# Delta rows of a chunked selective scan: three transfers by limb become three transfers by channel, and two projections change place with a product

## The chip, the cores and the metric

The program runs on one core of one Trainium2 chip. The metric is device time of one execution in microseconds. The core has a matrix engine (TensorE, PE in the profile; PEld is its weight load), a vector engine (VectorE, DVE), a scalar engine (ScalarE, ACT), a general engine (GpSimd, POOL) and a queue engine (SyncE, SP) that issues the DMAs. Each engine works through its own list of instructions in order and waits on semaphores that the others raise.

## The reference, cut to what matters

Three state-space layers run one after another over 64 sequences of 750, 375 and 187 steps; between layers neighbouring steps are averaged. A small recurrent layer and a mixture of experts follow.

```
dbc = einsum('ble,ce->blc', x, W_dbc)
delta, Bm, Cm = split(dbc, [1, 65])
delta = softplus(einsum('blr,er->ble', delta, W_dt) + b_dt)
dA  = exp(delta[..., None] * A)                      # A = -exp(A_log)
dBx = (delta * x)[..., None] * Bm[:, :, None, :]
h[t] = dA[t] * h[t-1] + dBx[t]
y = einsum('blen,bln->ble', h, Cm);   y + D * x
```

All of the change lies in the state-space part, in how delta reaches the product `delta * A`.

## The kernel before

A layer is cut into chunks of T = 5 time steps: 150, 75 and 38 chunks, 263 in all (`CHUNKS`). The program runs in periods, one chunk per period and one instruction list per engine. In period p:

- **POOL** (L339) multiplies the running state h of chunk p by dA, in ten slots: slot s is time step s // 2, half s % 2. Slot 0 waits until ACT has written all of dA of chunk p.
- **DVE** adds dBx to each slot (L396, from the PSUM tile psX). For odd slots it first multiplies psX by B (L392). POOL's slot s waits for the add of slot s - 2 (semaphore `s_h`). Between the slots DVE also makes delta of chunk p + 2: L418, L420 and L421 stand behind the add of slot 2 (`DL_SLOT`), a first remainder (L425, L426) behind slot 4 and a second (L430, L431) behind slot 5.
- **PE** goes through 24 steps. Step i starts with a product into psX if i is in `DX_STEPS` (L538 for even slots, L541 for odd ones; the entries 0, 2, 5, 7, ... belong to slots 1, 2, 3, 4, ...). Then `delta_broadcast` multiplies three (or two) channels of A with the rows of delta of chunk p + 1 (L598) into psD. Step 0 goes on with the projection C of chunk p (L557), step 2 with the projections of delta (L568) and of B (L569) for chunk p + 2, step 8 with a transpose (L572). At some steps the output product of the chunk before (L610) follows.
- **ACT** takes the exponential of each psD into dA of chunk p + 1 (L508, 24 times), copies C (L469) behind its first, and behind its third makes softplus of the projected delta (L477 to L486). At steps 9 and 12 it splits delta into bf16 limbs (L496 and L500). L496 waits for all earlier loads from the buffers that it writes over.
- **SP** issues, after the last remainder, the limbs of delta, B and the product to DRAM (`limbs_out`, L235 to L237), waits for the limbs of delta to land, and issues the three loads of `row` (L241); then the turned limbs (L243). In the period after it stores y (L267), loads the next input (L197, or L215 and L216 from layer 1 on) and loads `ub`, `ua` and `rdx` (`limbs_in`, L252 to L259).

`row[k]` holds, on 72 partitions, 3 limbs of delta times 3 limbs of A times 8 groups of 16 channels. The partition order was: limb of delta, copy, group. Each of the three loads brings one limb of delta to 24 partitions, all 16 channels of a group in one run of 5120 bytes, read three times from DRAM. PE waits for all three ahead of its first L598 of a chunk:

```python
if i == 0:
    pe.wait_ge(s_row[k], halves(c, c0) * ROWS)
```

`GROUPS` says which channels of a group step i reads: steps 0 to 3 read channels 0 to 2, steps 4 to 7 channels 3 to 5, 8 to 11 channels 6 to 8, and steps 12 to 23 channels 9 to 15.

Most periods run inside hardware loops with six periods in the body; at each turn of the loop the engines' lists start again.

Of the kernel before, what the change touches and what calls it, by code (L numbers as in the profile page):

```python
# [13 lines left out]
COLS = T * PAIRS  # L14
# [8 lines left out]
GROUPS = [(q, (0, 3, 6, 9, 12, 14)[m], (3, 3, 3, 3, 2, 2)[m]) for m in range(6) for q in range(4)]  # L23
STEPS = len(GROUPS)
LIMB9 = range(9)
YG = 4

C_STEP, Z_STEP, TR_STEP = 0, 2, 23
CZ_STEP, ZA_STEP, ZL_STEP, DT_STEP, P0_STEP, P1_STEP = 1, 3, 4, 8, 9, 12
DX_STEPS = (0, 2, 5, 7, 10, 12, 15, 17, 20)  # L30
Y_STEPS = (1, 4, 6, 9, 11, 14, 16, 19)
EV_STEPS = (5, 10, 15, 21)
DL_SLOT, R1_SLOT, P2_SLOT = 2, 4, 5
# [6 lines left out]
def ssm(nc, io):  # L40

    ctx = ExitStack()
    with ctx:
        def sb(name, shape, dt=FP32):
            return ctx.enter_context(nc.sbuf_tensor(name, shape, dt))
# [4 lines left out]
        def sem(name):  # L50
            return ctx.enter_context(nc.semaphore(name))
# [11 lines left out]
        row = [sb(f"row{k}", [128, 16, COLS], BF16) for k in range(2)]  # L63
# [14 lines left out]
        u3 = sb("u3", [T * 16, 2, 3, HALF], BF16)  # L78
        ysb = sb("ysb", [128, YG, T * HALF])
        yld = sb("yld", [YROWS, YT, 128])  # L80
# [4 lines left out]
        as3 = sb("as3", [HALF, 3, 3, HALF], BF16)  # L85
# [16 lines left out]
        ud = nc.dram_tensor("ud", [2, 3, 128, COLS], BF16, kind="Internal").ap()  # L102
        alz = nc.dram_tensor("alz", [3, 128 * HALF * 128], BF16, kind="Internal").ap()

        S = {n: sem(n) for n in (
            "s_const s_w0 s_w1 s_ea s_at s_as s_az s_ai s_al s_wb s_xq s_ud s_ux s_rdx0 s_rdx1 s_bt s_m s_dt s_q0 s_q1 s_q2 s_ua s_xt0 s_xt1 s_xt2 s_yl s_xp s_tr s_xo s_xs s_xin s_x1s s_zb s_za s_rz s_zl s_dl s_dd s_p0 "
            "s_r1 s_p1 s_p2 s_us s_row0 s_row1 s_um0 s_um1 s_cp s_cz s_db s_exp s_dxb s_u s_h s_c s_ev s_y").split()}
        s_row, s_um = [S["s_row0"], S["s_row1"]], [S["s_um0"], S["s_um1"]]
        s_rdx = [S["s_rdx0"], S["s_rdx1"]]
        s_xt = [S["s_xt0"], S["s_xt1"], S["s_xt2"]]  # L110
        block = ctx.enter_context(nc.Block())
        NCONST = 8 * 16
        ZEROED = 7
        ROWS = 3 * 16
        PRODUCTS = 10 * 16
        Z, B_, C_ = 0, 1, 2

# [31 lines left out]
        def wait(eng, s, value, least):  # L149

            if least > 0:
                eng.wait_ge(s, value)

        def snap(eng, v):

            return v if isinstance(v, int) else eng.snap(v)
# [5 lines left out]
        def halves(c, c0):  # L162

            return turn[0] * 3 + (c0 // 2 + 1)
# [6 lines left out]
        def _(sp):  # L171
# [9 lines left out]
            def expand_A(l):  # L181
                for c in LIMB9:
                    for b in range(2):
                        at0 = (8 * c + 4 * b) * HALF * 128 + 64 * b
                        dst = alz[l, at0:at0 + 4 * 80 * 128].rearrange("(q r n) -> q r n", q=4, n=128)[:, 0:16, 0:HALF]
                        sp.dma_start(dst, as3[:, l, c % 3, :]).then_inc(S["s_ai"], 16)

            def limbs_of_A(l):
                sp.wait_ge(S["s_ai"], 18 * 16 * (3 if l else 1))
# [40 lines left out]
            def limbs_out(c, c0):  # L230

                k, there = c0 % 2, snap(sp, c * 32 + 32)
                sp.wait_ge(S["s_p2"], c + 1)
                for f in range(2):
                    sp.dma_start(ud[k, :, :, 80 * f:80 * f + 80].rearrange("j n x -> n j x"), d3[:, f, :, :]).then_inc(S["s_ud"], 16)  # L235
                sp.dma_start(ubd[k].rearrange("l x n g -> n (l x) g"), d3[:, 3].rearrange("p l (x g) -> p (l x) g", x=4)).then_inc(S["s_us"], 16)
                sp.dma_start(ux[k].rearrange("l n x -> n l x"), d3[:, 2]).then_inc(S["s_ux"], 16)  # L237
                sp.wait_ge(S["s_ud"], there)
                for j in range(3):
                    src = ud[k, j].rearrange("(g e) x -> g (e x)", e=16).unsqueeze(0).broadcast_to([3, 8, 16 * COLS])  # L240
                    sp.dma_start(row[k][24 * j:24 * j + 24, :, :], src).then_inc(s_row[k], 16)  # L241
                sp.wait_ge(S["s_q2"], c + 1)
                sp.dma_start(uad[k].rearrange("b l x g e -> (x g) (b l) e"), u3[:].rearrange("r b l e -> r (b l) e")).then_inc(S["s_ua"], 16)  # L243

# [16 lines left out]
            def store_y(c, c0, l):  # L261

                at_t, there = [snap(sp, (c - FIRST[l]) * T + t) for t in range(T)], snap(sp, c * YG + YG)
                sp.wait_ge(S["s_ev"], there)
# [5 lines left out]
            def period(p, k, ls, p0):  # L270
# [33 lines left out]
                if l is not None:  # L304
                    limbs_out(c, c0)
                if p0 == 0:
                    expand_A(1)
                    expand_A(2)
# [127 lines left out]
        def _(act):  # L436
# [5 lines left out]
            def period(p, k, ls, p0):  # L442
                c, c0, l2 = p + 2, p0 + 2, ls[3]
# [4 lines left out]
                for i, (q, j, ne) in enumerate(GROUPS):  # L448
# [8 lines left out]
                    if i == 0 and ls[2] is not None:  # L457

                        wait(act, S["s_c"], (p - 1) * YG, (p0 - 1) * YG)
                        wait(act, S["s_u"], (p - 1) * SLOTS + 2, (p0 - 1) * SLOTS + 2)  # L460
                    if i == CZ_STEP and ls[1] is not None:

                        act.wait_ge(S["s_cp"], p + 1)
                        if p0 < 2:
                            act.wait_ge(S["s_w0"], ZEROED)
                        wait(act, S["s_c"], (p - 1) * YG, (p0 - 1) * YG)
                        for b in range(2):
# [19 lines left out]
                    if i == P0_STEP and l2 is not None:  # L487

                        act.wait_ge(S["s_dt"], c + 1)
                        if c0 > 0:  # L490
                            act.wait_ge(s_row[(c0 - 1) % 2], halves(c - 1, c0 - 1) * ROWS)
                            act.wait_ge(S["s_us"], c * 16)
                            act.wait_ge(S["s_ud"], c * 32)
                            act.wait_ge(S["s_ux"], c * 16)
                            act.wait_ge(S["s_ua"], c * 16)
                        nc.scalar.activation(d3[:, :, 0, :], limbs, ACT.Copy).then_inc(S["s_p0"], 1)  # L496
                        nc.scalar.activation(u3[:, :, 0, :], dx_limbs, ACT.Copy).then_inc(S["s_q0"], 1)
# [7 lines left out]
                    if ls[2] is not None:  # L505
                        act.wait_ge(S["s_db"], (p + 1) * STEPS + (i + 1))
                        e0 = 16 * q + j
# [4 lines left out]
            def evac(c, c0, g):  # L512
                act.wait_ge(S["s_c"], c * YG + (g + 1))
                if g == 0:
                    wait(act, S["s_y"], c * 80, c0)
                nc.scalar.activation(ysb[:, g, :], psC[:, 0:T * HALF], ACT.Copy).then_inc(S["s_ev"], 1)  # L516

            run(act, period)

        @block.tensor  # L520
        def _(pe):
# [4 lines left out]
            def products(c, c0, s):  # L526

                k, t, f = c0 % 2, s // 2, s % 2
                if s == 0:
                    pe.wait_ge(s_um[k], halves(c, c0) * PRODUCTS)  # L530
                if s == 1:
                    pe.wait_ge(s_rdx[k], halves(c, c0) * 16)
                wait(pe, S["s_h"], c * SLOTS + (s - 1), c0 * SLOTS + s - 1)
                for j in range(4):
                    if f == 0:
                        g = 4 * t + j
                        out = psX[:, s % 2, j // 2, :].rearrange("p (x f) -> p x f", x=4)[:, :, HALF * (j % 2):HALF * (j % 2) + HALF]
                        last = nc.tensor.matmul(out, ub[k][:, :, :, g].rearrange("p b n -> p (b n)"), ua[k][:, :, g, :], start=True, stop=True)  # L538
                    else:
                        one = rdx[k][:].rearrange("p e (x t a) -> p t e x a", x=4, t=T)[:, t]  # L540
                        last = nc.tensor.matmul(psX[:, s % 2, j // 2, 256 * (j % 2):256 * (j % 2) + 256], sel[:, j, :], one, start=True, stop=True)  # L541
                last.then_inc(S["s_dxb"], 1)

            def period(p, k, ls, p0):
                c, c0, l2 = p + 2, p0 + 2, ls[3]
                kx = c0 % 3
                for i in range(STEPS):
                    if i in DX_STEPS and ls[1] is not None:
                        products(p, p0, DX_STEPS.index(i) + 1)
                    if ls[2] is not None:  # L550
# [37 lines left out]

            def delta_broadcast(c, c0, i, l):
                (q, j, ne), k = GROUPS[i], c0 % 2  # L590
                if i == 0:
                    pe.wait_ge(s_row[k], halves(c, c0) * ROWS)
                    if c0 in FIRST:
                        pe.wait_ge(S["s_al"], 16 * (l + 1))
                if c0 > 0 or i >= 2:
                    pe.wait_ge(S["s_exp"], c * STEPS + (i - 1))
                for v in range(ne):
                    last = nc.tensor.matmul(psD[i % 2][:, v * COLS:(v + 1) * COLS], al[:, 16 * q + j + v, :], row[k][:, j + v, :], start=True, stop=True)  # L598
                last.then_inc(S["s_db"], 1)

            def y_matmul(c, c0, k, n):
# [4 lines left out]
                if h == 0:  # L606
                    wait(pe, S["s_ev"], c * YG + g, c0 * YG + g)
                czv = cz[c0 % 2][:].rearrange("p m h x -> p m (h x)")
# [582 lines left out]
def program(nc, io):  # L1191

    io["y2"] = nc.dram_tensor("y2", [CHUNKS[2] * T, PAIRS, 128], FP32, kind="Internal").ap()
    io["x2"] = nc.dram_tensor("x2", [CHUNKS[2], 128, COLS], FP32, kind="Internal").ap()
    ssm(nc, io)
    tail(nc, io)
# [62 lines left out]
```

## Time and profile before

| what | us |
|---|---|
| median of three runs (8094.93 to 8108.56) | 8097.52 |
| the profiled execution | 8083.83 |
| its span, first to last instruction | 8082.0 |

Busy shares over the span: PE 77%, POOL 76%, DVE 72%, ACT 59%. No engine is full, and the state-space part (the first 7040 us or so, where L339 and L598 run) repeats one pattern 263 times. So the page alone does not say what sets the time; one period has to be read in order of time, and the waits between engines have to be summed over many periods. The mean granted clock of TensorE is 0.854 of full speed.

### The profile page before, as it was taken

The page shows a single profiled execution, that of the slowest core. Times are in us where ns is not written, and L with a number is a line of the kernel's source. Part 1 is how long each engine was busy: PE and PEld are TensorE (multiplying, and loading weights), DVE is VectorE, ACT ScalarE, POOL GpSimd, SP SyncE. Part 2 cuts the span into 40 slices and gives each one's busy share as a digit, 9 for nine tenths or more (in the row PEclk, how much of TensorE's full clock was granted, in tenths as well). Part 3 has the DMA queues.
Part 4 walks back from the last instruction along what each step waited for, and adds up shares of the span by engine and source line. Part 5 has one row for each costly group of instructions (what it writes and reads, how often), then busy time and mean ns, then how long its engine had stood idle before and what let it go on. Part 6 is the DMA issues. An engine that isn't in the chain of part 4 may idle for free. (4 is left out here: it accounts for less than half of the span.)

```text
span 8082.0 us, 167874 instructions
## 1 busy us (share of the span) xinstructions
PE 6186.8 (77%) x49521; PEld 3618.1 (45%) x49521; DVE 5841.6 (72%) x7479; ACT 4780.4 (59%) x11257; POOL 6182.6 (76%) x2676
## 2 busy tenths in 40 slices
PE   5777777777777777777777777777777777769979
PEld 3444444444444444444444444444444444436645
DVE  5777777777777777777777777777777777743358
ACT  4666666666666666666666666666666666523322
POOL 5888988888888888888888888888888888800000
PEclk9888888888888888888888888888888888865569
DMA  2222222222222222222222222222232222210000
GB/s 84 50 50 49 51 49 49 50 49 50 49 49 51 49 49 50 50 49 50 62 62 61 61 62 61 61 61 62 61 73 61 61 60 62 47 35 0 0 2 15
DMA packets 1373122, 406.12 MB, mean 50 GB/s; under 512 B 1219954, under 2 KB 1308245, under 8 KB 1371494
## 3 DMA queue, kind: packets, MB, share of 16 engines
q1 hardware_dynamic: 1372261, 395.07, 21.5%
q8 instruction: 488, 8.00, 0.4%
q14 instruction: 373, 3.05, 0.1%
HBM read 273.33 MB, written 121.48 MB: 49 GB/s over the span
## 5 line engine op out<-in xcount | busy, mean ns | idle before, releaser
L339 POOL TENSOR_TENSOR h<-h 128x1024 f32<-128x1024 f32 x2624 | 6129.1, 2370 | 861.4 <-DVE h L396 776.9
L508 ACT ACTIVATE h<-psD 128x480 f32<-128x480 f32 (+1 forms) x6312 | 3491.0, 592 | 2098.7 <-PE psD L598 1978.5
L396 DVE TENSOR_TENSOR h<-h,psX 128x1024 f32<-128x1024 f32 x2630 | 3187.2, 1220 | 1103.4 <-POOL h L339 556.6
L598 PE MATMUL psD<-row,al 128*128 128x160 bf16 x16832 | 2114.1, 250 | 1268.2 <-ACT h L508 678.5
L598 PEld LDWEIGHTS psD<-row,al 128*128 128x128 bf16 x16832 | 1381.4, 105 | 1853.2 <-ACT h L508 1066.9
L610 PE MATMUL psC<-h,cz 128*32 128x320 f32 x16832 | 1714.6, 482 | 5.7 <-DVE h L396 4.0
L392 DVE TENSOR_TENSOR psX<-psX,bt 128x1024 f32<-128x1024 f32 x1315 | 1611.0, 1225 | 24.7 <-PE psX L541 24.4
L541 PE MATMUL psX<-rdx,sel 128*128 128x256 bf16 x5260 | 841.4, 282 | 414.8 <-DVE h L396 305.2
L538 PE MATMUL psX<-ua,ub 128*128 128x256 bf16 x5260 | 957.2, 310 | 8.4 <-DVE h L396 4.2
L538 PEld LDWEIGHTS psX<-ua,ub 128*128 128x128 bf16 x5260 | 594.9, 152 | 710.4 <-issue 479.8
L541 PEld LDWEIGHTS psX<-rdx,sel 128*128 128x128 bf16 x5260 | 409.8, 97 | 1065.7 <-issue 846.9
L812 POOL TENSOR_TENSOR hT<-hx,hT 128x352 f32 (+1 forms) x17 | 15.7, 925 | 652.5 <-ACT hx L1031 652.5
L516 ACT ACTIVATE ysb<-psC 128x320 f32<-128x320 f32 x1052 | 462.8, 440 | 60.8 <-PE psC L610 26.7
L418 DVE TENSOR_TENSOR psS<-psS,rz 128x160 f32<-128x160 f32 x263 | 87.5, 333 | 556.6 <-ACT psS L486 556.6
L610 PEld LDWEIGHTS psC<-h,cz 128*32 128x32 f32 x16832 | 344.4, 112 | 321.3 <-issue 80.3
L882 DVE SCALAR_TENSOR_TENSOR nt<-rt,bank 64x64 f32<-64x64 f32 x187 | 39.8, 213 | 333.6 <-PE bank L1135 333.6
L819 POOL TENSOR_TENSOR hcp<-hT,xnT 128x512 f32 (+1 forms) x12 | 15.2, 1271 | 274.8 <-PE bank L1171 261.7
L557 PE MATMUL psS<-xin,wbd 128*128 128x160 f32 x526 | 214.8, 512 | 0.0
L451 ACT ACTIVATE xin<-xin 128x160 f32<-128x160 f32 x113 | 38.0, 336 | 298.6 <-DVE xin L411 225.9
L568 PE MATMUL psS<-xin,wbd 128*128 128x160 f32 x526 | 186.6, 451 | 24.3 <-DMA xin<-xT_in 24.3
L477 ACT ACTIVATE zt<-psS,bd,wdt 128x160 f32<-128x160 f32 x263 | 127.4, 484 | 115.3 <-PE psS L569 112.4
L1017 ACT ACTIVATE rt<-bank 64x64 f32<-64x64 f32 x187 | 40.7, 218 | 261.2 <-PE bank L1134 261.2
(135 smaller groups left out, 4592.7 us busy)
## 6 DMA issues: line engine op xcount, KB each, us to landing
row<-ud SPq DMA_DIRECT2D x789, 120.0 KB
ub<-ubd SPq DMA_DIRECT2D x526, 90.0 KB
ua<-uad SPq DMA_DIRECT2D x2104, 22.5 KB
ud<-d SPq DMA_DIRECT2D x526, 60.0 KB, 1.9
y<-ysb SPq DMA_DIRECT2D x1315, 16.0 KB, 2.5
yld<-y SPq DMA_DIRECT2D x450, 40.0 KB
ubd<-d SPq DMA_DIRECT2D x263, 60.0 KB, 4.9
ux<-d SPq DMA_DIRECT2D x263, 60.0 KB, 4.6
```

What stands on the lines that cost most here:

```text
L339: nc.gpsimd.tensor_tensor(now, now, before, ALU.mult).then_inc(S["s_u"], 1)
L392: nc.vector.tensor_tensor(spread, spread, b_t, ALU.mult).then_inc(S["s_m"], 1)
L396: nc.vector.tensor_tensor(now, now, new, ALU.add).then_inc(S["s_h"], 1)
L477: nc.scalar.activation(zt[:], z, ACT.Abs, bias=bd[:, l2:l2 + 1], scale=wdt[:, l2:l2 + 1]).then_inc(S["s_za"], 1)
L508: nc.scalar.activation(hb[ke][:, :, :, :, e0:e0 + ne].rearrange("p a t x e -> p (a t x) e"), psD[i % 2][:, 0:ne * COLS].rearrange("p (e c) ...
L516: nc.scalar.activation(ysb[:, g, :], psC[:, 0:T * HALF], ACT.Copy).then_inc(S["s_ev"], 1)
L538: last = nc.tensor.matmul(out, ub[k][:, :, :, g].rearrange("p b n -> p (b n)"), ua[k][:, :, g, :], start=True, stop=True)
L541: last = nc.tensor.matmul(psX[:, s % 2, j // 2, 256 * (j % 2):256 * (j % 2) + 256], sel[:, j, :], one, start=True, stop=True)
L557: nc.tensor.matmul(psS[:, zone], wbd[:, C_ + ls[1] % 2, :], xin[k][:], start=True, stop=True).then_inc(S["s_cp"], 1)
L568: nc.tensor.matmul(psS[:, zone], wbd[:, Z, :], xin[kx][:], start=True, stop=True)
L598: last = nc.tensor.matmul(psD[i % 2][:, v * COLS:(v + 1) * COLS], al[:, 16 * q + j + v, :], row[k][:, j + v, :], start=True, stop=True)
L610: last = nc.tensor.matmul(psC[32 * j:32 * j + 32, 0:T * HALF], czv[:, 4 * g + j, 16 * h:16 * h + 32], hb[k][:, 2 * g + j // 2, :, 2 * (j % ...
```

## The change

The partition order of `row` becomes copy, limb of delta, group; the limbs of A are laid out to match (`c // 3` in place of `c % 3`). The three loads are cut by channel in place of by limb: each brings channels 0 to 2, 3 to 8 or 9 to 15 of all 24 source rows to all 72 partitions, in runs of 960, 1920 and 2240 bytes. Each has a semaphore of its own, and PE waits for one of them at step 0, 4 and 12. ACT's wait ahead of L496 names all three. The entry 2 of `DX_STEPS` becomes 3, so that the product of slot 2 stands behind the projections of delta and B in PE's list and no longer ahead of them.

```diff
+ROW_PARTS, ROW_STEPS = ((0, 3), (3, 9), (9, 16)), (0, 4, 12)
-DX_STEPS = (0, 2, 5, 7, 10, 12, 15, 17, 20)
+DX_STEPS = (0, 3, 5, 7, 10, 12, 15, 17, 20)
...
-        s_row, s_um = [S["s_row0"], S["s_row1"]], [S["s_um0"], S["s_um1"]]
+        s_um = [S["s_um0"], S["s_um1"]]
+        s_row = [[S["s_row00"], S["s_row01"], S["s_row02"]], [S["s_row10"], S["s_row11"], S["s_row12"]]]
...
-                        sp.dma_start(dst, as3[:, l, c % 3, :]).then_inc(S["s_ai"], 16)
+                        sp.dma_start(dst, as3[:, l, c // 3, :]).then_inc(S["s_ai"], 16)
...
-                for j in range(3):
-                    src = ud[k, j].rearrange("(g e) x -> g (e x)", e=16).unsqueeze(0).broadcast_to([3, 8, 16 * COLS])
-                    sp.dma_start(row[k][24 * j:24 * j + 24, :, :], src).then_inc(s_row[k], 16)
+                for r in range(3):
+                    e0, e1 = ROW_PARTS[r]
+                    src = ud[k].rearrange("j (g e) x -> (j g) e x", e=16)[:, e0:e1, :].rearrange("r e x -> r (e x)").unsqueeze(0).broadcast_to([3, 24, (e1 - e0) * COLS])
+                    sp.dma_start(row[k][0:72, e0:e1, :], src).then_inc(s_row[k][r], 16)
...
-                            act.wait_ge(s_row[(c0 - 1) % 2], halves(c - 1, c0 - 1) * ROWS)
+                            for r in range(3):
+                                act.wait_ge(s_row[(c0 - 1) % 2][r], halves(c - 1, c0 - 1) * 16)
...
+                if i in ROW_STEPS:
+                    pe.wait_ge(s_row[k][ROW_STEPS.index(i)], halves(c, c0) * 16)
                 if i == 0:
-                    pe.wait_ge(s_row[k], halves(c, c0) * ROWS)
```

## Rows read from the trace of the kernel before

**Rows 1.** Waits between engines, 1000 to 4000 us: us in total, times, longest.

```profile
POOL h L339 <- DVE h L396: 312.8, 145, 3.2
...
PE psD L598 <- DMA row<-ud: 216.5, 108, 3.5
...
POOL h L339 <- ACT h L508: 36.0, 114, 0.3
```

**Rows 2.** Stretches by layer: length, busy of five engines, clock, DMA share, GB/s.

```profile
1000.00:4000.00 3000.00, 2291.79 (x19838) 1320.01 (x19842) 2248.36 (x2498) 1904.94 (x4422) 2649.94 (x1135) 0.88 0.21 50
4300.00:6000.00 1700.00, 1303.02 (x11398) 756.60 (x11402) 1321.39 (x1594) 1090.79 (x2547) 1489.22 (x638) 0.88 0.29 62
6300.00:6900.00 600.00, 459.55 (x3996) 268.45 (x3995) 460.57 (x557) 391.10 (x917) 518.43 (x223) 0.88 0.28 61
```

**Rows 3.** Timeline of one period from 3003 us: start, duration, engine, line [idle before].

```profile
3003.76 2.15 SPq L241 DMA_DIRECT2D row<-ud  x3
...
3009.52 0.62 PE L541 MATMUL psX<-rdx,sel 128*128 128x256 bf16 x4 [1.33 <-DVE h L396]
...
3012.57 0.58 PE L598 MATMUL psD<-row,al 128*128 128x160 bf16 x3 [2.44 <-DMA row<-ud]
...
3015.32 1.07 PE L538 MATMUL psX<-ua,ub 128*128 128x256 bf16 x4
...
3017.20 0.47 PE L569 MATMUL psS<-xin,wbd 128*128 128x160 f32 x2
...
3019.61 0.33 DVE L418 TENSOR_TENSOR psS<-psS,rz 128x160 f32<-128x160 f32 x1 [1.96 <-ACT psS L486]
...
3021.54 2.35 DVE L396 TENSOR_TENSOR h<-h,psX 128x1024 f32<-128x1024 f32 x2
...
3023.30 0.44 ACT L496 ACTIVATE d<-psS 128x320 bf16<-128x320 f32 x1
```

**Rows 4.** Timeline of POOL alone, the same period.

```profile
3008.31 11.79 POOL L339 TENSOR_TENSOR h<-h 128x1024 f32<-128x1024 f32 x5 [0.32 <-ACT h L508]
3022.84 11.71 POOL L339 TENSOR_TENSOR h<-h 128x1024 f32<-128x1024 f32 x5 [2.74 <-DVE h L396]
3034.87 2.35 POOL L339 TENSOR_TENSOR h<-h 128x1024 f32<-128x1024 f32 x1 [0.32 <-ACT h L508]
```

**Rows 5.** Half-microsecond stretches, columns as in rows 2.

```profile
3006.50:3007.00 0.50, 0.31 (x2) 0.11 (x2) 0.50 (x2) 0.50 (x3) 0.50 (x1) 1.00 0.00 0
...
3012.00:3012.50 0.50, 0.00 (x0) 0.00 (x0) 0.50 (x1) 0.00 (x0) 0.50 (x1) 0.50 0.22 37
...
3015.00:3015.50 0.50, 0.50 (x5) 0.18 (x2) 0.00 (x0) 0.08 (x1) 0.50 (x2) 0.50 0.56 149
...
3018.50:3019.00 0.50, 0.50 (x7) 0.28 (x4) 0.00 (x0) 0.50 (x4) 0.50 (x1) 1.00 0.19 77
```

**Rows 6.** Timeline of DVE alone, the same period, its second half.

```profile
3030.05 1.22 DVE L396 TENSOR_TENSOR h<-h,psX 128x1024 f32<-128x1024 f32 x1
```

**Rows 7.** Timeline of a period at a turn of the loop, from 1717 us.

```profile
1717.22 1.03 PE L541 MATMUL psX<-rdx,sel 128*128 128x256 bf16 x4 [3.69 <-issue]
...
1718.86 0.58 PE L598 MATMUL psD<-row,al 128*128 128x160 bf16 x3 [0.61 <-DMA row<-ud]
...
1723.50 0.49 PE L569 MATMUL psS<-xin,wbd 128*128 128x160 f32 x2
...
1729.29 11.70 POOL L339 TENSOR_TENSOR h<-h 128x1024 f32<-128x1024 f32 x5 [2.90 <-DVE h L396]
```

**Rows 8.** Waits of the DMA queue SP, layer 1 (4300 to 6000 us).

```profile
SPq L235 <- DVE d L430: 139.4, 63, 4.5
SPq L267 <- ACT ysb L516: 33.4, 53, 1.0
```

**Rows 9.** The same, layer 2 (6300 to 6900 us).

```profile
SPq L235 <- DVE d L430: 35.5, 21, 2.9
SPq L267 <- ACT ysb L516: 10.0, 14, 0.9
```

More of the change, by code:

```diff
@@ L106, in ssm @@
             "s_const s_w0 s_w1 s_ea s_at s_as s_az s_ai s_al s_wb s_xq s_ud s_ux s_rdx0 s_rdx1 s_bt s_m s_dt s_q0 s_q1 s_q2 s_ua s_xt0 s_xt1 s_xt2 s_yl s_xp s_tr s_xo s_xs s_xin s_x1s s_zb s_za s_rz s_zl s_dl s_dd s_p0 "
-            "s_r1 s_p1 s_p2 s_us s_row0 s_row1 s_um0 s_um1 s_cp s_cz s_db s_exp s_dxb s_u s_h s_c s_ev s_y").split()}
-        s_row, s_um = [S["s_row0"], S["s_row1"]], [S["s_um0"], S["s_um1"]]
+            "s_r1 s_p1 s_p2 s_us s_row00 s_row01 s_row02 s_row10 s_row11 s_row12 s_um0 s_um1 s_cp s_cz s_db s_exp s_dxb s_u s_h s_c s_ev s_y").split()}
+        s_um = [S["s_um0"], S["s_um1"]]
+        s_row = [[S["s_row00"], S["s_row01"], S["s_row02"]], [S["s_row10"], S["s_row11"], S["s_row12"]]]
         s_rdx = [S["s_rdx0"], S["s_rdx1"]]
@@ L113, in ssm @@
         ZEROED = 7
-        ROWS = 3 * 16
         PRODUCTS = 10 * 16
```

## The prediction

> **What bounds the kernel now.** I first looked for the engine that does the long serial work. That is POOL: ten multiplications per chunk, each needing the one before it. Counting its instructions by stretch gives the period: 1135 in 3000 us are 113.5 chunks of 26.43 us in layer 0, 638 in 1700 us are 26.65 us in layer 1, and 223 in 600 us are 26.91 us in layer 2 [rows 2]. POOL is busy for 23.35 us of each, so some 3 us per chunk are waits. The sums of waits name them: POOL waits 312.8 us for DVE's add, 2.76 us per chunk, and 36.0 us for ACT's last exponential, 0.32 us per chunk [rows 1]. PE waits 216.5 us for the rows of delta, nearly 2 us per chunk [rows 1]. Whether these are one wait seen twice is read from one period in order of time.
>
> POOL starts slot 0 at 3008.31, runs five slots without a break, and then stands for 2.74 us ahead of slot 5 at 3022.84 [rows 4]. Slot 5 needs the add of slot 3, which DVE began at 3021.54; ahead of it DVE had waited for softplus of the next delta, and L418 ran at 3019.61 [rows 3]. Softplus needs the projections of delta and B, which PE ended at 3017.67, and PE came to them late: its product for slot 1 was over at 3010.14, then it stood 2.44 us for `row`, until 3012.57, and between the row wait and the projections lay the product of slot 2, 1.07 us [rows 3]. So the chain is row load, PE steps 0 to 2, projections, softplus, L418, add of slot 3, POOL slot 5. It feeds itself: that delta becomes the next row load. From 3022.84 to the next slot 0 at 3034.87 POOL runs without a break but for 0.32 us [rows 4]. The sample period is 26.56 us, its wait 2.74 us against a mean of 2.76, so it is typical.
>
> **The load in three parts.** SP issues the loads at 3003.76 [rows 3], no DMA engine moves anything from 3006.5 to 3007.0, and they still move in 3012.0 to 3012.5 [rows 5]. The three loads are 368.6 KB. A stretch in which `ub`, loaded with the same threefold copy, is alone moves 77 GB/s at a DMA share of 0.19 [rows 5], about 3 of 16 engines; at that rate 368.6 KB take 4.8 us, which fits 3007 to 3012. The first new part is 72 runs of 960 bytes, 69.1 KB: 0.9 us at 77 GB/s. Shorter runs can be slower. The nearest row is the input load of 640-byte rows: 149 GB/s at a share of 0.56 [rows 5] is 16.6 GB/s for each engine, or 50 GB/s on three, and 1.4 us. I take 0.9 to 1.4 us. Adding half a microsecond from the last data to PE, as now (data until about 3012.1, PE at 3012.57), it has landed by 3008.4 to 3008.9, and PE is free for it at 3010.14. The row wait is gone with 1.2 to 1.7 us to spare. The second part, 138.2 KB, lands 1.8 to 2.8 us later, ahead of step 4, which stands behind the projections; the third, 161.3 KB, 2.1 to 3.2 us later again, by 3015 at the latest, where step 12 comes after 3020.
>
> The number of DMAs and their order in SP's list stay, so the turned limbs behind them are issued when they were. The DMA share says that the load runs on three engines. The Trainium skill, page DMA: Bandwidth & Descriptors, section Why a DMA increments its semaphore by 16 and not by 1, gives the reason: a transfer from SP uses the largest number of engines up to 16 that divides the slowest dimension of both sides, and here that is the leading copy dimension of 3, before and after. This speaks against the change, as the load gets no wider and its last byte lands no sooner; the trace agrees (0.19 is 3 of 16). Were PE to need all channels at step 0, the split would by that rule bring nothing.
>
> **The step that is moved.** PE starts at 3010.2 in place of 3012.57, and the product (1.07 us) leaves the way to the projections. They end at 3017.67 - 2.4 - 1.07 = 3014.2, and L418 could run at 3019.61 - 3.47 = 3016.1. The product now ends at 3015.3. Its add also needs POOL's slot 2, which ends at 3008.31 + 3 x 2.36 = 3015.4, so the move costs nothing there: add from 3015.5 to 3016.7. L418 stands behind that add in DVE's list and runs at 3016.75, 2.86 us earlier than now. Slot 5 followed L418 by 3.23 us, so it could start at 3019.98; slot 4 ends at 3020.10. The wait of 2.74 us goes whole. These steps are taken at durations with the granted clock at 0.50, as at 3015 [rows 5]; PE idles less now, and if the clock stays up they get shorter, but L418 is held by the add by then, so I count nothing for it.
>
> **What is late next.** DVE. Adds 3 and 4 now run from 3021.54 to 3023.89 [rows 3], so add 4 ends 1.05 us after slot 5 starts. With POOL not waiting, add 4 cannot start before slot 4 ends, and ends 1.3 us after slot 5 starts: 0.25 us later against POOL. From add 4 on DVE has work without a gap up to the add of slot 7 (3030.05 to 3031.27 [rows 6]); 3.60 us after its end POOL starts the next slot 0 [rows 4], because PE's step 20 waits for it and four exponentials follow. So 0.25 us come back as a longer wait for ACT. The ordinary period becomes 26.56 - 2.74 + 0.27 = 24.1 us, a gain of 2.47 us.
>
> At a turn of the loop, one period in six, PE's product of slot 1 comes 3.69 us late by itself, and the row wait behind it is only 0.61 us [rows 7]. There the projections end at 1723.99 - 0.6 - 1.07 = 1722.3, the product at 1723.4, its add at 1724.65, L418 right behind it and slot 5 3.23 us later: about 1727.95 against 1729.29, a gain of 1.3 us. The mean is 5/6 x 2.47 + 1/6 x 1.3 = 2.28 us.
>
> The change adds two waits on PE and two on ACT. No row shows the price of a wait that is already met; it lies between nothing and the 0.32 us which the shortest hand-over of the rows takes, POOL behind ACT [rows 4]. Behind PE's waits stand only the steps that also wait for psD; behind ACT's stands L496. I take 0.08 us for all and 0.6 us as the far end. So layer 0 gains 2.2 us per chunk.
>
> From layer 1 on SP has more to issue. Its waits are (139.4 + 33.4) / 63.8 = 2.7 us per chunk in layer 1 [rows 8], so it works for 23.9 of 26.65 us; in layer 2 they are (35.5 + 10.0) / 22.3 = 2.0 us [rows 9], 24.9 of 26.91 us. With POOL at about 24.2 us, SP is as long as the period. What waits for a late SP is PE's step 0, with a margin of only 1.2 to 1.7 us. Two queues of like length that lose time at different places do not quite meet the longer one, so I take 24.7 and 25.2 us: gains of 1.95 and 1.7 us.
>
> **Sum.** 150 x 2.2 + 75 x 1.95 + 38 x 1.7 = 330 + 146 + 65 = 541 us. The profiled execution took 8083.83 us, which gives 7543; the median of the runs shown lies 13.7 us above it, so the forecast is 7555 us.
>
> **Rivals.** (1) A new wait in place of the old: L425 on DVE needs L496, which ran at 3023.30 to 3023.74 on ACT and stood right ahead of it. It has to come 2.5 us earlier, and it stands behind nine exponentials whose first starts 2.4 us earlier. If ACT falls short there by 1.2 us, every add behind it and POOL's slot 7 are late by it: a gain of 1.25 us, 263 x 1.25 = 329, 7769 us. For it: the match is close. Against it: PE's first steps get shorter if the clock holds. (2) The first part lands no sooner than the rest, because the parts are drained together. Then only the moved step is left: projections end at 3016.6, the product at 3017.7, its add at 3018.95, L418 at 3019.0, a gain of 0.65 us per chunk, 171 us, 7926 us. Against it: three transfers in one queue, and no row of a later one ahead. (3) Short runs are so slow that the third part is late for L496, which waits for all three. The data start at 3007 and L496 at 3023.3, so it decides below 368.6 KB / 16.3 us = 22.6 GB/s; slower than before it is below 19.6 GB/s, when the lost time passes 2.5 us. At 17 GB/s the load takes 21.7 us, 5.4 us too long: 263 x (5.4 - 2.47) = 770 us more, 8870 us. Against it: even 640-byte rows give 50 GB/s on three engines.
>
> **How the numbers follow.** Forecast 0.66 (7440 to 7660), a new wait 0.20 (7660 to 7850), part 0 not sooner 0.07, no change 0.03, short runs 0.04. If nothing is given back in layers 1 and 2 and the added waits cost nothing, the gain is 150 x 2.4 + 75 x 2.5 + 38 x 2.3 = 635 us, 7462 us. The upper end takes in the middle of rival 1. So the range is 7460 to 7770. About 0.2%, 16 us, is what a measurement can tell from no change: faster 0.93, same 0.03, slower 0.04.
>
> **What would show it.** PE's wait for `row` falls from 216.5 us in the 3000 us of layer 0 to near nothing, POOL's wait for DVE from 312.8 to under 100 us, POOL's wait for ACT grows beyond 0.32 us per chunk, L418 no longer waits for L486, the granted clock does not fall below 0.88, and in layers 1 and 2 SP's waits nearly vanish. It is wrong if DVE waits ahead of L425, or if PE still waits for `row` at step 0, 4 or 12.

## The result, and the profile after

| | us |
|---|---|
| kernel before, median beside it on the same chip | 8100.91 |
| changed kernel, median (7476.97 to 7494.59) | 7485.67 |
| ratio, with its 95% interval | 0.924 (0.9224 to 0.9256) |
| profiled execution of the changed kernel | 7476.97 |

The time falls by 615 us; the two profiled executions differ by 8083.83 - 7476.97 = 606.9 us. The mean granted clock over the span rises from 0.854 to 0.888. In the changed kernel POOL's multiplication is L341, DVE's add L398, the step behind softplus L420 (L418 before), PE's delta step L602 (L598), its products L541 for even slots and L544 for odd ones (L538 and L541), its output product L614, ACT's exponential L511. Other kernels may be a line or two off.

The first view is the stretches by layer, as in [rows 2] (length, busy time of PE, PE's loads, DVE, ACT and POOL with counts, granted clock, DMA share, GB/s).

```profile
900.00:3500.00 2600.00, 2063.65 (x19072) 1213.76 (x19064) 2147.87 (x2398) 1825.66 (x4251) 2541.60 (x1091) 0.94 0.23 55
3900.00:5400.00 1500.00, 1183.68 (x10758) 696.03 (x10757) 1239.97 (x1502) 1030.82 (x2404) 1403.43 (x602) 0.91 0.31 66
5700.00:6300.00 600.00, 476.46 (x4316) 281.65 (x4314) 495.99 (x600) 421.35 (x988) 560.60 (x241) 0.91 0.31 66
```

POOL's count, ten to a chunk, gives the period: 2600 / 109.1 = 23.83 us in layer 0 (26.43 before), 24.92 in layer 1 (26.65), 24.90 in layer 2 (26.91). The gains, times the chunks, are 150 x 2.60 + 75 x 1.73 + 38 x 2.01 = 596 us of the 606.9. So the time went where the chunks run, and most of it in layer 0. There the busy time of POOL per chunk is 2541.6 / 109.1 = 23.30 us, which leaves it 0.54 us of waits.

The second view is the waits between engines over 900 to 3500 us (us in total, times, longest), against [rows 1].

```profile
DVE h L398 <- PE psX L541: 74.4, 41, 2.3
PE psX L544 <- issue: 54.0, 16, 3.8
POOL h L341 <- DVE h L398: 45.5, 63, 1.2
...
POOL h L341 <- ACT h L511: 12.7, 41, 0.4
...
DVE psS L420 <- ACT psS L488: 6.0, 18, 0.4
```

POOL's wait for DVE is 45.5 / 109.1 = 0.42 us per chunk, from 2.76, and its wait for ACT 0.12, from 0.32. PE's wait for `row` has no line left. L420 hardly waits for softplus. The first line is a wait of DVE's add for PE's product of an even slot. It is down from 199.3 us in 3000, but where it stands now matters below.

In layers 1 and 2 PE does still wait for `row`. The first line is from 3900 to 5400 us, the second from 5700 to 6300 us:

```profile
PE psD L602 <- DMA row<-ud: 37.0, 26, 3.1
PE psD L602 <- DMA row<-ud: 24.6, 18, 3.3
```

That is 0.6 us per chunk in layer 1 and 1.0 in layer 2, where the kernel before waited 2.1 and 2.3 (134.8 us from 4300 to 6000 and 52.0 from 6300 to 6900).

The third view is one period in order of time, the stretch that answers to [rows 3, 4, 6].

```profile
1148.13 25.64 POOL L341 TENSOR_TENSOR h<-h 128x1024 f32<-128x1024 f32 x11 [0.32 <-ACT h L511]
...
1149.80 0.37 PE L602 MATMUL psD<-row,al 128*128 128x160 bf16 x3
...
1151.83 0.43 PE L572 MATMUL psS<-xin,wbd 128*128 128x160 f32 x2
...
1152.10 0.60 PE L541 MATMUL psX<-ua,ub 128*128 128x256 bf16 x4
...
1153.86 0.32 ACT L488 ACTIVATE psS<-zt 128x160 f32<-128x160 f32 x1
...
1155.25 1.22 DVE L398 TENSOR_TENSOR h<-h,psX 128x1024 f32<-128x1024 f32 x1 [1.05 <-POOL h L341]
1156.39 0.33 DVE L420 TENSOR_TENSOR psS<-psS,rz 128x160 f32<-128x160 f32 x1
...
1158.31 1.22 DVE L398 TENSOR_TENSOR h<-h,psX 128x1024 f32<-128x1024 f32 x1
1158.58 0.44 ACT L499 ACTIVATE d<-psS 128x320 bf16<-128x320 f32 x1
...
1159.91 1.22 DVE L398 TENSOR_TENSOR h<-h,psX 128x1024 f32<-128x1024 f32 x1 [0.38 <-POOL h L341]
...
1161.05 0.49 DVE L427 TENSOR_TENSOR psS<-psS,d 128x320 f32<-128x320 f32 x1
...
1167.02 1.22 DVE L398 TENSOR_TENSOR h<-h,psX 128x1024 f32<-128x1024 f32 x1
...
1167.48 0.74 PE L614 MATMUL psC<-h,cz 128*32 128x320 f32 x8
...
1168.30 0.63 PE L544 MATMUL psX<-rdx,sel 128*128 128x256 bf16 x4
...
1169.76 1.33 ACT L511 ACTIVATE h<-psD 128x320 f32<-128x320 f32 x3
```

POOL runs eleven slots without a break: this chunk is POOL's own work, about 23.3 us. The chain of before is loose at each link. PE starts its first delta step without a wait, the projections end at 1152.26, the softplus of ACT at 1154.18, and L420 runs 2.2 us later, because it stands behind the add of slot 2. The add of slot 3 ends at 1159.53, and slot 5, at 1148.13 + 5 x 2.33 = 1159.78, finds it done.

Not every chunk is like this one. POOL's timeline has the start of slot 0 of each chunk. From the first turn to the end of layer 0's loop there are 115 ordinary chunks and 23 at a turn. In before the ordinary ones take 26.2 us on average and those at a turn 27.3; now it is 23.5 and 25.7. The ordinary ones fall into two groups by the granted clock from 2 to 6 us behind slot 0, when PE goes through its first steps. In 28 it is 0.50, the lower of the clock's two levels, all along, and they take 24.1 us on average. In 87 it is 0.57 to 1.00, and they take 23.3. All of the 28 are above 24 us and all of the 87 below 23.4. This is one of the 28, whose slot 0 starts at 907.9 us:

```profile
914.00:915.00 1.00, 1.00 (x5) 0.82 (x5) 0.00 (x0) 0.42 (x2) 1.00 (x2) 0.50 0.21 32
914.59 0.99 PE L541 MATMUL psX<-ua,ub 128*128 128x256 bf16 x4
915.62 1.22 DVE L398 TENSOR_TENSOR h<-h,psX 128x1024 f32<-128x1024 f32 x1 [1.65 <-PE psX L541]
919.98 11.73 POOL L341 TENSOR_TENSOR h<-h 128x1024 f32<-128x1024 f32 x5 [0.43 <-DVE h L398]
932.00 55.91 POOL L341 TENSOR_TENSOR h<-h 128x1024 f32<-128x1024 f32 x24 [0.29 <-ACT h L511]
```

The projections end and the product of slot 2 follows, 7.7 us behind slot 0 in place of 4.6 in the chunk above. The add of slot 2 waits for that product, and POOL waits ahead of slot 5 and again ahead of the next slot 0. In each of the 28 the add of slot 2 is late in this way, and in none of the 87.

### The profile page after: what moved, and what is told of

Read it like the earlier page. It is cut to its first block and busy times, and to the rows that moved or that the text cites. A ratio compares the mean times of both kernels' runs of the same rounds, so it can differ in the third digit from the quotient of the medians.

```text
span 7475.2 us, 168062 instructions
## 1 busy us (share of the span) xinstructions
PE 5906.9 (79%) x49521; PEld 3507.4 (47%) x49521; DVE 5816.2 (78%) x7479; ACT 4772.8 (64%) x11257; POOL 6177.2 (83%) x2676
## 3 DMA queue, kind: packets, MB, share of 16 engines
q1 hardware_dynamic: 1410133, 395.07, 23.4%
## 5 line engine op out<-in xcount | busy, mean ns | idle before, releaser
L341 POOL TENSOR_TENSOR h<-h 128x1024 f32<-128x1024 f32 x2624 | 6123.8, 2379 | 263.8 <-DVE h L398 225.8
L511 ACT ACTIVATE h<-psD 128x480 f32<-128x480 f32 (+1 forms) x6312 | 3481.8, 592 | 1511.7 <-PE psD L602 1428.2
L398 DVE TENSOR_TENSOR h<-h,psX 128x1024 f32<-128x1024 f32 x2630 | 3199.5, 1220 | 1047.5 <-POOL h L341 682.1
L602 PE MATMUL psD<-row,al 128*128 128x160 bf16 x16832 | 2007.2, 242 | 747.4 <-ACT h L511 606.3
L602 PEld LDWEIGHTS psD<-row,al 128*128 128x128 bf16 x16832 | 1324.4, 101 | 1388.4 <-ACT h L511 1095.1
L614 PE MATMUL psC<-h,cz 128*32 128x320 f32 x16832 | 1653.2, 467 | 7.4 <-DVE h L398 4.0
L544 PE MATMUL psX<-rdx,sel 128*128 128x256 bf16 x5260 | 869.8, 289 | 557.3 <-DVE h L398 417.6
L544 PEld LDWEIGHTS psX<-rdx,sel 128*128 128x128 bf16 x5260 | 417.2, 99 | 1241.2 <-issue 739.4
L541 PE MATMUL psX<-ua,ub 128*128 128x256 bf16 x5260 | 877.8, 291 | 49.7 <-DVE h L398 35.9
L541 PEld LDWEIGHTS psX<-ua,ub 128*128 128x128 bf16 x5260 | 599.5, 151 | 503.0 <-DVE h L398 236.9
L519 ACT ACTIVATE ysb<-psC 128x320 f32<-128x320 f32 x1052 | 461.3, 439 | 61.2 <-PE psC L614 26.2
L614 PEld LDWEIGHTS psC<-h,cz 128*32 128x32 f32 x16832 | 339.2, 110 | 306.7 <-issue 43.7
L571 PE MATMUL psS<-xin,wbd 128*128 128x160 f32 x526 | 167.1, 409 | 28.1 <-DMA xin<-xT_in 24.4
L471 ACT ACTIVATE cz<-psS 64x160 f32<-64x160 f32 x526 | 172.2, 327 | 14.7 <-PE psS L560 3.6
L560 PE MATMUL psS<-xin,wbd 128*128 128x160 f32 x526 | 178.0, 433 | 4.3 <-DVE xin L413 2.8
```

The costliest lines, as they stand in the source:

```text
L341: nc.gpsimd.tensor_tensor(now, now, before, ALU.mult).then_inc(S["s_u"], 1)
L398: nc.vector.tensor_tensor(now, now, new, ALU.add).then_inc(S["s_h"], 1)
L471: nc.scalar.activation(cz[kc][h, :, 0:3:2, 8 * b:8 * b + T].rearrange("p (x a) h t -> p x a h t", a=2), psS[h, zone].rearrange("p (x t a h ...
L511: nc.scalar.activation(hb[ke][:, :, :, :, e0:e0 + ne].rearrange("p a t x e -> p (a t x) e"), psD[i % 2][:, 0:ne * COLS].rearrange("p (e c) ...
L560: nc.tensor.matmul(psS[:, zone], wbd[:, C_ + ls[1] % 2, :], xin[k][:], start=True, stop=True).then_inc(S["s_cp"], 1)
L571: nc.tensor.matmul(psS[:, zone], wbd[:, Z, :], xin[kx][:], start=True, stop=True)
```

## The experiments

Four chips were used, and the kernel before ran on each: 8101 us beside the changed kernel above, 8086 in the runs down to the longer SP list, 8043 in those with the wide load and the turns, 8033 in the last three. As these differ by up to 0.9%, and the changed kernel's ratio from 0.924 to 0.9297, times are compared on one chip.

**Each half of the change alone.** The step moved, with the old loads:

```diff
-DX_STEPS = (0, 2, 5, 7, 10, 12, 15, 17, 20)
+DX_STEPS = (0, 3, 5, 7, 10, 12, 15, 17, 20)
```

> The kernel before with one entry of DX_STEPS changed (2 to 3), so the product of slot 2 stands behind the projections; the row loads stay as they were. My theory: PE still waits for all of row until step 0, and only the 1.07 us of the product leave the way, of which the add of slot 2 lets 0.65 us per chunk through: about 171 us, near 7930 us. Rival (the move carries the gain and the split is idle): near 7490 us. Rival (the move does nothing by itself): near 8100 us.

Measured: 7907.53 against 8085.88, ratio 0.9778 (0.9762 to 0.9794). That is 178 us, close to the 171 expected, and the wait for the rows stays; its waits from 1000 to 3500 us:

```profile
POOL h L339 <- DVE h L396: 190.3, 198, 3.6
...
PE psD L598 <- DMA row<-ud: 169.1, 86, 3.1
```

The split loads without the move (the changed kernel with the second entry of `DX_STEPS` back at 2):

> The changed kernel with the product of slot 2 put back ahead of the projections. My theory: the split carries most of the gain. Where TensorE runs at its full clock L420 is held by the add of slot 2 in any case and nothing is lost; where it runs at half clock (about a third of the chunks, and the turns of the loop) softplus comes some 1 us later. 263 x 0.45 us = 120 us more, near 7605 us. Rival (the move is worth nothing beside the split): near 7486 us. Rival (the two parts add up as sums): 7486 + 171 = 7657 us.

Measured: 7498.8 against 8085.88, ratio 0.9278 (0.9262 to 0.9293). The expectation of 7605 missed by 106 us, and the rival near 7486 came closest: nearly the whole gain comes without the move.

**The parts loaded apart, but waited for together.** Loads and the moved step as in the change; PE takes all three waits at step 0:

```diff
-                if i in ROW_STEPS:
-                    pe.wait_ge(s_row[k][ROW_STEPS.index(i)], halves(c, c0) * 16)
+                if i == 0:
+                    for r in range(3):
+                        pe.wait_ge(s_row[k][r], halves(c, c0) * 16)
```

> The changed kernel with its three transfers by channel, but PE waits for all three at step 0. My theory: the load is no wider than before, its last byte lands when it did, so the row wait of some 2 us per chunk is back and only the moved product is left: near 7930 us, within 60 us of the run with the move alone. Rival (the layout of the transfers over 72 partitions is what helps, not the waiting for a part): near 7486 us.

Measured: 7952.7, ratio 0.9836 (0.982 to 0.9853). Its waits from 1000 to 3500 us:

```profile
POOL h L341 <- DVE h L398: 194.4, 200, 3.4
PE psD L603 <- DMA row<-ud: 179.9, 89, 2.9
```

The new loads waited for together bring nothing over the old ones: they take 45 us more (7952.7 against 7907.5, within the 60 expected), and PE's wait for them is a little longer. What counts is that PE may start on the first part; the shape of the loads by itself gains nothing. Where the 45 us arise is open.

The DMA packets in the traces show the same directly. The runs of 5120, 960, 1920 and 2240 bytes belong to `row` alone, so each load can be followed; these are medians over 138 chunks of layer 0, from the start of the first issue. In before the last byte lands after 8.4 us, and in the changed kernel after 8.5. But the first part is there after 4.5 us and the second after 6.3. From first to last byte the whole load takes 6.2 us in both.

**SP's list made longer.** Two small transfers, which nobody reads, behind the load of `rdx`:

```diff
...
+                at_c = snap(sp, c)
+                for v in range(2):
+                    sp.dma_start(spare[bass.ds(at_c, 1), v, :, :].rearrange("c p n -> (c p) n"), ident[:, 0:16]).then_inc(S["s_spare"], 16)
...
```

> The changed kernel with two more small DMAs per chunk in SP's list, behind the load of rdx (128 partitions x 64 bytes to a spare DRAM tensor that nobody reads). It measures whether SP's list is the bound. My theory: SP has some 5 us to spare per chunk in layer 0 and none in layers 1 and 2, so layer 0 keeps its 23.8 us per chunk, and layers 1 and 2 get longer by the two issues, about 1 us per chunk: 113 us more in all, near 7600 us. Rival (POOL, DVE or the turns of the loop set layers 1 and 2): near 7486 us.

Measured: 7600.31, ratio 0.9401 (0.9385 to 0.9417). Against the changed kernel's ratios on other chips (0.924 to 0.9297) that is some 84 to 130 us more; 113 were expected. Stretches of this kernel:

```profile
900.00:3500.00 2600.00, 2070.51 (x19074) 1217.73 (x19072) 2148.92 (x2399) 1827.43 (x4251) 2543.93 (x1091) 0.93 0.24 56
4000.00:5400.00 1400.00, 1078.36 (x9559) 635.77 (x9559) 1105.61 (x1336) 920.95 (x2136) 1247.35 (x534) 0.88 0.30 64
```

The changed kernel has this in the second one:

```profile
4000.00:5400.00 1400.00, 1102.21 (x10032) 648.32 (x10029) 1156.47 (x1401) 961.32 (x2242) 1308.85 (x562) 0.91 0.31 66
```

Layer 0 has the same 1091 slots as without the two transfers: there SP has time to spare. In layer 1 the count falls from 562 to 534, 24.9 to 26.2 us per chunk: there SP sets the period. The waits of SP in layer 1 of the changed kernel (3900 to 5400 us), against [rows 8], agree.

```profile
SPq L243 <- DMA ud<-d: 22.4, 22, 2.9
SPq L236 <- DVE d L432: 6.9, 8, 1.4
SPq L269 <- ACT ysb L519: 1.6, 3, 0.8
```

SP waits 6.9 us for DVE's delta in 60 chunks, from 139.4 in 64; in layer 2 (5700 to 6300 us) its queue has no wait left, against [rows 9].

**One wide load in place of the three.** The limbs of A are laid out for it, one transfer brings all 72 rows with the row of `ud` as the outer dimension, and PE and ACT wait once:

```diff
-                        at0 = (8 * c + 4 * b) * HALF * 128 + 64 * b
-                        dst = alz[l, at0:at0 + 4 * 80 * 128].rearrange("(q r n) -> q r n", q=4, n=128)[:, 0:16, 0:HALF]
+                        at0 = (24 * (c % 3) + 12 * b + c // 3) * HALF * 128 + 64 * b
+                        dst = alz[l, at0:at0 + 4 * 208 * 128].rearrange("(q r n) -> q r n", q=4, n=128)[:, 0:16, 0:HALF]
...
-                for r in range(3):
-                    e0, e1 = ROW_PARTS[r]
...
-                    sp.dma_start(row[k][0:72, e0:e1, :], src).then_inc(s_row[k][r], 16)
+                src = ud[k].rearrange("j (g e) x -> (j g) (e x)", e=16).unsqueeze(1).broadcast_to([24, 3, 16 * COLS])
+                sp.dma_start(row[k][0:72, :, :], src).then_inc(s_row[k][0], 16)
...
```

> The changed kernel, but row is loaded by one transfer of all 16 channels, with the 24 source rows as outer dimension and the three copies inside (partition order limb, group, copy; the limbs of A laid out to match). PE waits for all of it at step 0. By the Trainium skill, page DMA: Bandwidth & Descriptors, section Why a DMA increments its semaphore by 16 and not by 1, 24 and 72 rows can go to 12 engines where a leading dimension of 3 goes to 3. My theory, from the rows: what cost time was that the whole load ran on 3 engines (4.8 us) ahead of step 0; on four times as many it takes about 1.2 us and need not be split. Layer 0 then keeps 23.8 us per chunk, and SP has two issues less (1.4 us per chunk), which layers 1 and 2 get back as far as POOL and the turns let them, about 0.9 us per chunk: 100 us less than the changed kernel, near 7385 us. Rival (the load does not get wider and only the split helps): near 7930 us, as with waiting for all parts. Rival (SP is not the bound in layers 1 and 2): near 7486 us.

Measured: 7398.18 against 8043.48, ratio 0.9203 (0.9187 to 0.9218). The changed kernel ran beside it:

> The changed kernel once more, as it is, beside the three others on the same chip: near 7486 us, and the ratio to the kernel before near 0.924. Beside it the run with the split alone (ratio 0.928) is judged: if this one's interval reaches 0.927 again, nothing can be said of the moved step; if it lies at 0.924, the moved step is worth about 0.4%.

Measured: 7467.75, ratio 0.9289 (0.9274 to 0.9305). Its interval reaches 0.927 again, so by this run nothing could be said of the moved step. The wide load gains 70 us over the changed kernel; some 100 were expected. Half-microsecond stretches inside the load, first in the changed kernel, then here (other transfers, the stores of y among them, move in the same stretches):

```profile
1172.00:1172.50 0.50, 0.00 (x0) 0.00 (x0) 0.50 (x1) 0.00 (x0) 0.50 (x1) 1.00 0.33 107
...
1174.50:1175.00 0.50, 0.50 (x9) 0.06 (x2) 0.50 (x1) 0.47 (x2) 0.50 (x1) 1.00 0.27 93
```

```profile
1120.00:1120.50 0.50, 0.00 (x0) 0.00 (x0) 0.50 (x1) 0.00 (x0) 0.50 (x1) 1.00 0.69 246
1120.50:1121.00 0.50, 0.00 (x0) 0.00 (x0) 0.45 (x1) 0.00 (x0) 0.50 (x1) 1.00 0.86 238
```

All traffic together goes at about 240 GB/s in place of 100. The packets of `row` alone tell more. The wide load takes 2.4 us here (1119.2 to 1121.6), and 2.7 in the median of 138 chunks in place of 6.2; 1.2 were expected. By the Trainium skill, page DMA: Bandwidth & Descriptors, section Why a DMA increments its semaphore by 16 and not by 1, outer dimensions of 24 and 72 give 12 engines where 3 and 72 gave 3; the trace agrees: mostly 12 packets of the wide load are in flight at a time, and 3 of the loads of before and of the changed kernel. Stretches of the kernel with the wide load:

```profile
900.00:3500.00 2600.00, 2051.79 (x19041) 1205.78 (x19042) 2143.67 (x2394) 1823.40 (x4243) 2538.20 (x1089) 0.94 0.25 55
...
4000.00:5400.00 1400.00, 1130.74 (x10388) 666.31 (x10386) 1194.88 (x1450) 992.49 (x2321) 1350.45 (x580) 0.93 0.33 68
```

Layer 0 gains nothing (1089 slots against 1091 beside it): all of the wide load lands 4.7 us behind its issue, no sooner than the first part of the split load beside it (4.4). Layer 1 gains (580 against 565). There the two land as in layer 0 (4.7 and 4.4), but SP, which sets the period, issues one transfer of 0.8 us in place of three of 2.1 together. So in this kernel the wide load is worth its two issues, and not its speed.

**Turns of the loop.** The body is written for twelve periods in place of six, so that half as many turns are left:

```diff
-                n = (b - a + 1) // 6
+                n = (b - a + 1) // 12
...
-                        for j in range(6):
-                            period(i * 6 + (a + j), (a + j) % 3, layers(a + j), a + j)
+                        for j in range(12):
+                            period(i * 12 + (a + j), (a + j) % 3, layers(a + j), a + j)
...
```

> The changed kernel with twelve periods in the body of each hardware loop in place of six, so half the turns. Chunks at a turn take 25.7 us in layer 0 against 23.5 us for the others, and 29.4 against 24.2 us in layer 1. My theory: the stall belongs to the turn. Layer 0 loses 12 turns x 2.2 = 26 us; layers 1 and 2 up to 9 turns x 5.2 = 47 us, less what SP takes back as the bound: 7415 to 7460 us. Rival (the stall goes with the amount of code, not with the turn): near 7486 us or above.

Measured: 7405.64, ratio 0.921 (0.9195 to 0.9226), 62 us less than the changed kernel beside it; 26 to 71 were expected (7486 less 7460 or 7415). Both together:

> Both of the last two edits. My theory: wide rows take SP off the bound, and then each turn that is left out counts whole: 7385 - 12 x 2.2 - 9 x 3 = 7330 us, a version ahead of both kernels. Rival (the two take the same time away): near 7385 us.

Measured: 7316.76, ratio 0.9105 (0.909 to 0.912). This is the fastest of all, 151 us under the changed kernel beside it; the two alone make 70 + 62 = 132, so the rival, by which they take the same time away, is out. What a turn costs is seen in layer 1 of the changed kernel, in order of time from 4000 us:

```profile
4007.28 1.03 PE L544 MATMUL psX<-rdx,sel 128*128 128x256 bf16 x4 [4.43 <-issue]
...
4008.32 0.34 ACT L453 ACTIVATE xin<-xin 128x160 f32<-128x160 f32 x1 [5.75 <-issue]
...
4010.46 0.58 PE L602 MATMUL psD<-row,al 128*128 128x160 bf16 x3 [2.15 <-issue]
```

PE stands for 4.43 us and again for 2.15 us, ACT for 5.75 us, with nothing that the profile names as waited for. The run with twelve periods shows that this belongs to the turn: in layer 0 its chunks at a turn take 25.6 us, about as with six periods (25.8 beside it), and the seventh period of the body, which was a turn before, takes 23.4. So the rival, by which the stall goes with the amount of code, is out. What the engines do in a turn stays open.

**The move once more.** Changed kernel, split alone, and the wide load without the move, on one chip (before: 8032.52):

> The changed kernel beside the split alone on one chip, in five rounds, to settle what the moved step is worth once the rows come early. My theory from the first run with the split alone (L420 is held by the add of slot 2 in ordinary chunks, with or without the move): the two agree within 0.3%. Rival (the move is worth the 0.4% by which their ratios on two chips differed): this one is 25 to 35 us the shorter.

> The split alone, the product of slot 2 ahead of the projections, beside the run above. My theory: within 0.3% of it. Rival: 25 to 35 us longer.

> The wide single transfer of row (as in e5_wide_rows) with the product of slot 2 back ahead of the projections. My theory: the move is worth nothing measurable here either, so the ratio is that of e5_wide_rows within 0.4%, some 0.9% under the changed kernel of this call. Rival (the move is needed where SP is not the bound): 0.4% or more above that.

Measured: 7468.83 (0.9297, 0.9284 to 0.9309) with the move, 7481.72 (0.9317, 0.9304 to 0.933) without. The intervals overlap, yet the slowest run with the move (7471.94) lies under the fastest without (7480.46): the move is worth about 13 us, 0.17%, as expected within 0.3%. In the split alone DVE's timeline shows why it isn't more:

```profile
1159.69 1.22 DVE L398 TENSOR_TENSOR h<-h,psX 128x1024 f32<-128x1024 f32 x1 [1.03 <-POOL h L341]
1160.83 0.33 DVE L420 TENSOR_TENSOR psS<-psS,rz 128x160 f32<-128x160 f32 x1
```

L420 stands right behind the add of slot 2 here too, without a wait for softplus. That is an ordinary chunk of 23.4 us. Sorted by the granted clock from 2 to 6 us behind slot 0, the ordinary chunks of layer 0 on this chip show where the 13 us come from. At 1.00 the move is worth nothing: 23.3 us with and without it. At 0.50 it saves 0.8 us, 24.1 against 24.9, but there are 24 such chunks with it and 14 without. In between it saves 0.3. In sum that is 10 us over the 115 chunks. The waits change place too: without the move DVE waits 13.8 us in 2600 for the product and 43.8 for softplus ahead of L420, with it 71.1 and 4.9.

The wide load without the move took 7430.76 (0.9251, 0.9238 to 0.9264). Against the changed kernel on its chip it stands at 7430.76 / 7468.83 = 0.9949; with the move it stood at 7398.18 / 7467.75 = 0.9907. It was expected some 0.9% under the changed kernel, within 0.4% of the run with the move, and lies 0.5% under it; so the expectation just missed. The move may be worth 0.4% where SP has time, but these are two chips, and it is no more than a hint.

## Why the prediction was right or wrong

The forecast of 7555 us was 69 us above the time, and the time lies inside its range; the mechanism held in layer 0, and several terms were off, some in opposite directions.

- **The row wait** goes in layer 0, as predicted. With all parts waited for it stays (179.9 us in 2500) and so does most of the time, so it is the wait on the first part that pays, as the prediction said of a PE that needs all channels at step 0. In layers 1 and 2 it does not go: 0.6 and 1.0 us per chunk are left. The prediction named any such wait as a sign of being wrong. Its own passage on SP allowed for it, as a late SP makes PE wait at step 0, but the sign did not except these layers.
- **The first part** lands 4.5 us behind the first issue in the median; its data were reckoned to end 4.1 to 4.6 us behind it (3007.9 to 3008.4), so the margin was right. Two errors cancel in it, which is luck: its packets take 2.2 us and not 0.9 to 1.4, and they begin 2.2 us behind the issue and not 3.2, as in the one period that was read.
- **The chain behind it** follows as worked out: projections, softplus, L420 right behind the add of slot 2, and no wait ahead of slot 5. Outside the turns and the chunks at 0.50 the 2.74 us go whole.
- **The clock's term, "I count nothing for it",** failed. The steps were taken at 0.50, and a higher clock was to be worth nothing, as the add holds L418. The forecast of 24.1 us for an ordinary chunk is what the 28 at 0.50 take, but by luck: in the one shown the moved product ends 7.7 us behind slot 0 and not 7.0, and POOL still waits 0.43 us ahead of slot 5. The 87 others take 23.3 us, without a wait of POOL. So the higher clock goes with 0.8 us less in three of four ordinary chunks, and "the move costs nothing there" holds only for these.
- **The moved step** was counted as 1.07 us on the way to the projections. This step failed: beside the split it is worth about 13 us of the 607. The prediction's own later sentence, that L418 is held by the add, is what hides it. Alone it is worth 178 us; the working of rival 2 (171 us) had that right.
- **"So 0.25 us come back as a longer wait for ACT"** failed, and with it the 3.60 us from the end of slot 7's add to the next slot 0, which I had taken as a fixed hand-over. (The sum then has 0.27 for the 0.25.) From the end of add 4 to the end of add 7 DVE takes 7.11 us in the period shown, where before it took 7.38, so the 0.25 us are gone by there. In before PE itself was late there, on PE's timeline from 3029 us:

```profile
3031.26 0.74 PE L610 MATMUL psC<-h,cz 128*32 128x320 f32 x8
3031.94 0.63 PE L541 MATMUL psX<-rdx,sel 128*128 128x256 bf16 x4
```

  The add ended at 3031.27, but PE's output product held the next product until 3031.94. In the changed kernel the output product is over at 1168.22, before the add ends at 1168.24, and the product follows at 1168.30; the last exponential ends at 1171.09 and slot 0 starts at about 1171.4, 3.2 us behind the add. In this chunk POOL waits for nobody. The wait for ACT is left at the turns and in the chunks at 0.50, in 41 of 109, at 0.3 us as before and not longer. The ordinary chunk takes 23.5 us on average where I said 24.1.
- **The turn** was to gain 1.3 us. In layer 0 a chunk at a turn went from 27.3 to 25.7 us, 1.6 us, the mean of 23 turns; the waits of one in POOL's timeline are

```profile
1129.43 2.37 POOL L341 TENSOR_TENSOR h<-h 128x1024 f32<-128x1024 f32 x1 [0.16 <-DVE h L398]
1132.57 2.37 POOL L341 TENSOR_TENSOR h<-h 128x1024 f32<-128x1024 f32 x1 [0.77 <-DVE h L398]
1136.10 11.70 POOL L341 TENSOR_TENSOR h<-h 128x1024 f32<-128x1024 f32 x5 [1.16 <-DVE h L398]
```

  with 0.32 us more ahead of the next slot 0, 2.4 us in all. In the three other turns between 980 and 1440 us that show two such waits it is 2.1 to 2.2 us. At 2.1 to 2.4 us every sixth chunk that is 0.35 to 0.40 of the 0.54 us per chunk that POOL still waits; the chunks at 0.50 make up most of the rest. In layer 1 the turn did the opposite of what I took: some 27.8 us became some 29.4. That SP is late there and the turn's own stall then add up fits, for with the wide load it is about 27.2; it isn't shown apart.
- **Layer 0 in sum** gained 2.60 us per chunk against 2.2: 60 us of the miss. **Layer 1** gained 1.73 against 1.95, 16 us too few; **layer 2** 2.0 against 1.7, 12 us more. SP as the bound there was right, and two transfers more or fewer moved the time there and nowhere else; only its sizes were off. The 0.08 us for the added waits were not measured apart; the 87 ordinary chunks of 23.3 us, ten slots of 2.33, leave no room for them on POOL's path.
- **The rivals.** (1) is out as it was told: L499 ran at 1158.58 and L427 at 1161.05, right behind an add. A wait is left at another place, and smaller: where the clock is 0.50, the add of slot 2 waits for the moved product. (2) is out: the first part lands 4 us ahead of the last (4.5 and 8.5 us behind the issue). (3) is out: the last part lands when the old load did (8.5 and 8.4), and L499, which waits for all three, runs 10.5 us behind slot 0 where L496 ran 15.0 behind it.
- **The granted clock** did not fall below 0.88 but rose, to 0.94 in layer 0.

## What to carry to other kernels

Where a chain passes through a load, ask how much of the load its first consumer needs, and wait for that alone: the same bytes at the same speed took 7952.7 us waited for together and 7498.8 in parts on one chip, the second even without the moved step, and that is most of the gain. Two remedies for one wait do not add up; once the first has put the chain behind another engine's order, cost the second anew. A hand-over measured between two engines can hold a third one's queue, so look at what that one was doing before you carry the figure over. And one sample period is one clock: where the granted clock differs from period to period, read one at each level.

## What was not expected of the hardware

- One load of 368.6 KB took 2.7 us, mostly with 12 packets in flight, with 24 and 72 as its outer dimensions; three loads of the same rows took 6.2 us, with 3 in flight, with 3 and 72.
- A turn of the loop leaves PE and ACT standing for 2 to 6 us each; halving the turns took 62 us, 0.8%, off. What they do there is open.
- The granted clock in layer 0 is 0.96 without the moved step and 0.93 with it, on one chip. The stretch of the split alone on that chip, and below it that of the changed kernel:

```profile
900.00:3500.00 2600.00, 2053.16 (x19044) 1177.41 (x19043) 2145.60 (x2393) 1827.63 (x4246) 2537.79 (x1090) 0.96 0.23 55
```

```profile
900.00:3500.00 2600.00, 2071.86 (x19092) 1218.93 (x19090) 2149.52 (x2400) 1828.15 (x4254) 2544.37 (x1092) 0.93 0.23 55
```

  The slots are all but equal (1090 and 1092). That does not say that the clock costs nothing: an ordinary chunk at 0.50 takes 0.8 us more than one at 1.00 with the move and 1.6 more without it, and there are more of them with it (24 of 115 against 14). Why it differs was not tried.
